# q and k of the Gram stage from high and low parts: three fp32r matmuls in place of one fp32 matmul

**Trace summary.** How to read it: one execution, slowest core, us unless ns; L and a number is a source line. 1 busy time by engine, 2 the same in 40 slices (tenths; PEclk the granted TensorE clock), 3 DMA queues, 4 the chain that set the end, 5 groups by cost and what they waited for, 6 DMA issues and landing times. The chain is left out here.

```text
span 11068.6 us, 167308 instructions
## 1 busy us (share of the span) xinstructions
PE 10325.9 (93%) x57564; PEld 7042.7 (64%) x57564; DVE 7937.7 (72%) x10976; ACT 5548.0 (50%) x9047; POOL 3710.7 (34%) x3206
## 2 busy tenths in 40 slices
PE   8989998999998999999999999997999899888888
PEld 3339994346665666666666666665888788734444
DVE  7771215874442777777777777777888788889999
ACT  6770003667775444444444444443555455566776
POOL 5660000258885000000000000001333566578887
PEclk9999999999998999999999999998999999999999
DMA  5553233589998777777777777773443333277776
GB/s 168 171 160 80 76 78 103 160 219 308 310 314 276 209 212 210 210 213 213 208 212 213 211 210 210 212 209 117 142 149 138 122 138 138 117 194 202 201 200 187
DMA packets 1329065, 2052.62 MB, mean 185 GB/s; under 512 B 92144, under 2 KB 1068400, under 8 KB 1274736
## 3 DMA queue, kind: packets, MB, share of 16 engines
q1 hardware_dynamic: 1328240, 2041.93, 63.8%
HBM read 1194.79 MB, written 779.67 MB: 178 GB/s over the span
## 5 line engine op out<-in xcount | busy, mean ns | idle before, releaser
L1597 DVE SCALAR_TENSOR_TENSOR conv_ffn()_acc<-conv_ffn()_t,all_w,conv_ffn()_acc 128x1024 f32<-128x1024 f32 x2048 | 2509.7, 1276 | 125.4 <-ACT conv_ffn()_acc L1537 125.4
L1461 PE MATMUL psum<-conv_ffn()_win,conv_ffn()_bands 120*96 120x256 f32 (+1 forms) x10496 | 2493.7, 385 | 0.0
L1461 PEld LDWEIGHTS psum<-conv_ffn()_win,conv_ffn()_bands 120*96 120x96 f32 (+1 forms) x10496 | 1703.7, 167 | 805.7 <-issue 367.0
L1941 POOL TENSOR_TENSOR line_attention(row,)_sq<-line_attention(row,)_ct 128x512 f32<-128x512 f32 x256 | 265.9, 1039 | 4737.2 <-ACT line_attention(row,)_ct L1881 4736.3
L648 PE MATMUL psum<-conv_qk,gram()_g 128*128 128x128 f32 x6144 | 756.0, 280 | 10.4 <-DMA gram()_g<-scratch_glob 10.4
L2301 POOL TENSOR_TENSOR ffn()_lo<-ffn()_z,ffn()_stack 64x512 fp32r<-64x512 f32 x512 | 677.9, 1324 | 250.0 <-POOL ffn()_xlo L2293 204.6
L648 PEld LDWEIGHTS psum<-conv_qk,gram()_g 128*128 128x128 f32 x6144 | 707.4, 192 | 29.2 <-DMA gram()_g<-scratch_glob 12.0
L1546 ACT ACTIVATE conv_ffn()_made<-psum 96x512 f32<-96x512 f32 (+1 forms) x576 | 342.5, 595 | 734.4 <-PE psum L1461 733.6
L676 DVE COPY gram()_qk<-psum 128x512 f32<-128x512 f32 x256 | 176.9, 691 | 722.2 <-PE psum L648 722.2
L1029 POOL TENSOR_TENSOR local_branch(True,)_y<-local_branch(True,)_xg,local_branch(True,)_r 128x512 f32<-128x512 f32 x128 | 162.4, 1268 | 1401.7 <-DVE local_branch(True,)_r L998 1401.7
L1472 PE MATMUL psum<-all_w,conv_ffn()_h 128*128 128x64 f32 x4096 | 519.0, 282 | 116.8 <-DVE conv_ffn()_h L1607 113.6
(11 more groups left out here) (316 smaller groups left out, 23046.2 us busy)
## 6 DMA issues: line engine op xcount, KB each, us to landing
scratch_t<-conv_ffn()_wide SPq DMA_DIRECT2D x256, 520.0 KB, 5.7
conv_ffn()_other<-scratch_d SPq DMA_DIRECT2D x128, 1024.0 KB, 11.7
conv_ffn()_zx<-scratch_z SPq DMA_DIRECT2D x256, 325.0 KB, 6.3
conv_ffn()_win<-scratch_t SPq DMA_DIRECT2D x640, 121.9 KB
conv_ffn()_win<-scratch_t SPq DMA_DIRECT2D x576, 128.0 KB
scratch_z<-project_out()_z SPq DMA_DIRECT2D x128, 520.0 KB, 6.4
conv_ffn()_zy<-scratch_z SPq DMA_DIRECT2D x128, 520.0 KB, 8.6
gram()_g<-scratch_glob SPq DMA_DIRECT2D x256, 258.0 KB, 3.9
```

The costliest lines, as they stand in the source:

```text
L1461: last = pe.matmul(ps_toe[p % 2][0:size, W * j:W * j + W], bands_sb[0:count * rows, at + size * dx:at + size * dx + size], win_sb[0:count ...
L1597: dve.scalar_tensor_tensor(acc, window(s, o, t), w("dw3")[:, t:t + 1], acc, ALU.mult, ALU.add).then_inc(s_tap, 1)
```

**Starting point.**

| what | value |
|---|---|
| median time of 3 runs | 11060.07 us (11054.78 to 11075.61) |
| time of the profiled execution, and its span | 11070.48 us, 11068.6 us |
| Gram stage, first to last matmul of L648 | 836.9 to 1731.6 us |
| busy there, of 894.7 us: PE, PEld, DVE, ACT | 894.70, 846.76, 177.56, 0.00 us |
| granted TensorE clock there, and in the whole program | 1.00, 0.98 |
| DMA share and rate there | 0.30, 76 GB/s |

**Computes.**

```python
x = x + _sgsa(_layernorm(x, ln1_w, ln1_b), ...)        # x: (4, 64, 256, 256) fp32
# in _sgsa:
proj = _conv1x1(x, in_proj_w)
local, glob = jnp.split(proj, 2, axis=1)               # glob: (4, 32, 256, 256)
qkv = _dwconv(_conv1x1(glob, qkv_w), qkv_dw)           # 1x1 conv, then 3x3 depthwise
q, k, v = jnp.split(qkv, 3, axis=1)
q, k, v = (hd(q), hd(k), hd(v))                        # (b, 4 heads, 8, 65536)
q, k = (l2n(q), l2n(k))
attn = jnp.einsum('bhcn,bhdn->bhcd', q, k) * temperature[None]
# top-k mask, softmax, times v, out projection; then a gated conv FFN with an 8x8 FFT,
# then layer 1: linear attention along rows and along columns, and an MLP
```

**Change tried.** The group of pixels and the matrix are each split in two fp32r tensors: the high part is a copy to fp32r on ScalarE, the low part is the difference of the value and its high part on VectorE. Each matmul of the convolution becomes three: high by low, high by high, low by high, all into the same place of PSUM. VectorE splits two groups ahead of the one in work. The products are left in fp32. The load of a group now waits for the low part of the group three before it.

```diff
--- before.py
+++ after.py
@@ -617,10 +617,13 @@
     n_units = n_groups * n_bank
     units = per_image * n_bank
     g_sb = sb("g", [P, NG, PAIRS, GP])
+    ghi_sb, glo_sb = [sb(n, [P, NG, PAIRS, GP], F32R) for n in ("ghi", "glo")]
+    whi_sb, wlo_sb = [sb(n, [P, 3, P], F32R) for n in ("whi", "wlo")]
     qk_sb = sb("qk", [P, NQ, 4, P])
     odd_sb = sb("odd", [64, B, 64])
     g_in = Slots(k.sem, "g", NG, per=2)
-    s_qk, s_qkc, s_gram, s_kept = [k.sem(n) for n in ("qk", "qkc", "gram", "kept")]
+    s_whi, s_wlo, s_hi, s_lo, s_qk, s_qkc, s_gram, s_kept = [
+        k.sem(n) for n in ("whi", "wlo", "hi", "lo", "qk", "qkc", "gram", "kept")]
     glob = k.dram["glob"]
     ps_gram = k.banks[NB:NB + 2]
 
@@ -628,8 +631,8 @@
         @block.sync
         def _(sp):
             for s in range(n_groups):
-                if n_bank * (s - NG + 1) > 0:
-                    sp.wait_ge(s_qk, n_bank * (s - NG + 1))
+                if s >= NG:
+                    sp.wait_ge(s_lo, s - NG + 1)
                 for m in range(2):
                     sp.dma_start(g_sb[C * m:C * m + C, s % NG, :, :].rearrange("p r x -> p (r x)"),
                                  row_pairs(glob, s, per_image, PAIRS, GP, m)).then_inc(g_in.sem_of(s), 16)
@@ -638,15 +641,18 @@
         def _(pe):
             def conv(u):
                 s = u // n_bank
-                pe.wait_ge(g_in.sem_of(s), g_in.count(s))
+                pe.wait_ge(s_lo, s + 1)
                 if u - NB + 1 > 0:
                     pe.wait_ge(s_qkc, u - NB + 1)
                 for g in range(4):
                     px = (u % n_bank) * 4 + g
                     row, col = px * P // W, px * P % W
+                    out = k.banks[u % NB][:, P * g:P * g + P]
                     for dx in range(3):
-                        last = pe.matmul(k.banks[u % NB][:, P * g:P * g + P], g_sb[:, s % NG, row, col + dx:col + dx + P],
-                                         k.conv_qk[:, dx, :], start=(dx == 0), stop=(dx == 2))
+                        hi, lo = [t[:, s % NG, row, col + dx:col + dx + P] for t in (ghi_sb, glo_sb)]
+                        pe.matmul(out, hi, wlo_sb[:, dx, :], start=(dx == 0), stop=False)
+                        pe.matmul(out, hi, whi_sb[:, dx, :], start=False, stop=False)
+                        last = pe.matmul(out, lo, whi_sb[:, dx, :], start=False, stop=(dx == 2))
                 last.then_inc(s_qk, 1)
 
             def products(u):
@@ -661,14 +667,31 @@
                         last = pe.matmul(ps_gram[b % 2][half, 0:C], qk_sb[:, u % NQ, g, half], qk_sb[:, u % NQ, g, half],
                                          start=(v == 0 and g == 0), stop=(v == units - 1 and g == 3))
                 last.then_inc(s_gram, 1)
+            pe.wait_ge(s_wlo, 1)
             for t in range(n_units + 2):
                 if t >= 2:
                     products(t - 2)
                 if t < n_units:
                     conv(t)
 
+        @block.scalar
+        def _(act):
+            act.activation(whi_sb[:, :, :], k.conv_qk[:, :, :], ACT.Copy).then_inc(s_whi, 1)
+            for s in range(n_groups):
+                act.wait_ge(g_in.sem_of(s), g_in.count(s))
+                if s >= NG:
+                    act.wait_ge(s_qk, n_bank * (s - NG + 1))
+                act.activation(ghi_sb[:, s % NG, :, :], g_sb[:, s % NG, :, :], ACT.Copy).then_inc(s_hi, 1)
+
         @block.vector
         def _(dve):
+            def low(s):
+                dve.wait_ge(s_hi, s + 1)
+                if s >= NG:
+                    dve.wait_ge(s_qk, n_bank * (s - NG + 1))
+                dve.tensor_tensor(glo_sb[:, s % NG, :, :], g_sb[:, s % NG, :, :], ghi_sb[:, s % NG, :, :].bitcast(F32),
+                                  ALU.subtract).then_inc(s_lo, 1)
+
             def copy(u):
                 dve.wait_ge(s_qk, u + 1)
                 if u - NQ + 1 > 0:
@@ -682,11 +705,17 @@
                     dve.wait_ge(s_gram, u + 1)
                     dve.tensor_copy(k.gram[:, b, :], ps_gram[b % 2][0:64, 0:64])
                     dve.tensor_copy(odd_sb[:, b, :], ps_gram[b % 2][64:P, 0:C]).then_inc(s_kept, 1)
+            dve.wait_ge(s_whi, 1)
+            dve.tensor_tensor(wlo_sb[:, :, :], k.conv_qk[:, :, :], whi_sb[:, :, :].bitcast(F32), ALU.subtract).then_inc(s_wlo, 1)
+            low(0)
+            low(1)
             for t in range(n_units + 3):
                 if t >= 3:
                     keep(t - 3)
                 if t < n_units:
                     copy(t)
+                if t % n_bank == 0 and t // n_bank + 2 < n_groups:
+                    low(t // n_bank + 2)
             dve.wait_ge(s_kept, B)
             dve.tensor_tensor(k.gram[:, :, :], k.gram[:, :, :], odd_sb[:, :, :], ALU.add)
 
```

**Outcome.** The edit cost 12.6% of the run time.

The changed kernel takes 12464.65 us (median; 12454.32 to 12478.29), the kernel before 11067.84 us in the same measurement: ratio 1.1259, 95% interval 1.1234 to 1.1284, or 1397 us more. The profiled execution of the changed kernel has a span of 12452.3 us.

A forecast was written before the change was run, and what follows sets the result against it. TensorE was taken to bound the Gram stage: 36 x 0.114 = 4.10 us a unit for 2.87, over 256 units 315 us, splits some 3 us once; in all about +300 us, so 11360 us, range 11300 to 11430.

The forecast's parts named there:

- the direction: Whole kernel: the change makes it slower, given a chance of 0.89, against faster 0.09 and same 0.02.
- the size: Whole kernel: about +300 us in all, for a predicted time of 11360 us.
- The load as the floor of a record: Gram-stage convolution on TensorE: loading 128 weight columns sets each record's cost at some 0.114 us; fp32r gives no relief.
- the sum: Gram-stage convolution: 36 x 0.114 = 4.10 us a unit in place of 2.87, so 315 us more over 256 units.
- the step that failed: Gram-stage convolution: every fp32r record of a unit priced at 0.114 us, with no clock level named.
- a worse case near 12540 us: Gram-stage convolution: fp32r at 128 columns runs as many passes as fp32, 36 x 0.240 us; no chance of its own.
- The other side: Gram-stage convolution: loads hide behind the stream, 36 x 0.060 = 2.16 us a unit, kernel near 10880 us; faster had 0.09.
- The splits: Gram stage, VectorE: an estimated 1.4 us for two units, off the path, adding some 3 us once before the first matmul.

**Why the direction was right and the size wrong by a factor of nearly five.**

**The main cause.** The changed kernel is 1397 us slower (12464.65 against 11067.84 us) mostly because TensorE ran its whole Gram stage at the half clock. It enters the stage at 0.50, as the kernel before does, and the new stream of matmuls never raises it. With 12 fp32 matmuls of 512 columns put ahead of that same stream, the clock was 1.00 for all of it and the kernel took 11454.55 us, 1.0317 times the kernel before instead of 1.1259 times.

**The two parts.** A unit of the stage (there are 256) took 3.49 us before, 4.77 us in the new form at the full clock (with 40 such fp32 matmuls ahead of it), and (3125.9 - 856.9)/255 = 8.90 us in the new form as measured. The extra weight loads cost (4.77 - 3.49) x 256 = 328 us and the clock (8.90 - 4.77) x 256 = 1057 us. Together that is 1385 us of the 1394 us by which the end of the stage moved (1733.7 to 3128.0 us).

**The load as the floor of a record: right.** The forecast took from a stage with 64 moving columns that the load of 128 columns of weights sets a record (one matmul instruction in the profile) at 0.114 us, and that fp32r loads no faster than fp32. At the full clock the records came every 0.112 us, and every 0.061 us when the stationary side was cut to 64 columns and the moving side left as it was. The Trainium skill, "TensorE: Matmul & The Clock Gate", section "LDWEIGHTS (loading the stationary operand)", gives a load as its columns divided by 1.2, in ns; an estimate by it is 107 ns for 128 columns and 53 ns for 64. The spacing of the records at the full clock agrees with that within some 8 ns, and their load rows, which overlap, are longer. The Trainium skill, "TensorE: Matmul & The Clock Gate", section "Weight-path perf modes — Fast Weight Load (FWL) and DoubleRow", asks for an input that is not FP32 for fast weight loads; the fp32r loads here show no such speed, at the full clock they last 192 ns as those of fp32 do. In the terms of the sum, 36 records at 0.114 us and the 0.62 us that the products took before make 4.72 us a unit; at the full clock it was 4.77 us.

**The clock: the step that failed.** The sum, 36 x 0.114 us a unit, priced every record at the full clock, and no condition of it named the clock. The mean of the stage, 1.00, hid what the trace of the kernel before shows at its start: 0.50 from 832 to 840 us, and 1.00 only after the fp32 matmuls had run for some us. That this recovery would come with the new stream as well was taken for granted. It did not: at 0.50 a record took 0.213 us instead of 0.112. With one of the three passes, high by high, read as fp32 and the other two left in fp32r, the clock rose from the same start and the kernel took 11749.27 us, although it had 12 more records a unit.

**A stream without gaps is not enough.** In the changed kernel TensorE was busy for all 400 of the 400 us from 1100 to 1500 us and the clock was 0.50; the fp32 stream of before had come to 1.00 within 8 us. The Trainium skill, "TensorE: Matmul & The Clock Gate", section "What's actually happening", has the half rate as the default and activity as what releases it; the 0.50 before the first matmul and the rise of the fp32 stream agree. In the section "HAM oscillation — how this bites in real kernels" of the same page of the Trainium skill the rule is to have no long idle gaps. The new stream had none and stayed at 0.50, so here the measurement decides.

**The nearest number was for a false reason.** The forecast named a worse case near 12540 us, that fp32r of 128 columns runs as many passes as fp32, 0.240 us a matmul. The measured time is close to it by luck, and a reader of the time alone would call it confirmed. Three runs say otherwise: the kernel before with each fp32 matmul made as two of 64 moving columns, without any fp32r, also stayed at 0.50 (13113.77 us); the fp32r matmuls behind a burst of 40 fp32 ones, at the full clock, needed 0.112 us each; and with 64 stationary columns in place of 128 they needed 0.061 us. The other side, loads hidden behind a single pass and a faster kernel, needed records of 0.060 us; that happened with the 64 stationary columns only, where half of the pixels are left out (10931.23 us).

**The splits: right.** They were forecast off the path but for some 3 us at the start. The low part took 1.22 us on VectorE and the high part 1.06 us on ScalarE for two units; TensorE's first matmul came 4.5 us later than before (841.4 for 836.9 us). Some 2 us of that the stage ahead already brought in this execution, the rest is the first two splits, and TensorE never waited for a split again.

**What stays open.** What makes one stream raise the clock and another not is not shown. It was seen on five streams only (raised: fp32 as before, one of the three passes in fp32, 64 stationary columns; not raised: the new one, fp32 in halves of 64 moving columns), and how few matmuls would do as a burst was not searched. Each experiment but the burst of 12 was run once; the differences that the argument rests on are hundreds of us. Whether the new stream would also keep the full clock across a later stall was not tried; the stage has none.

**What to carry to other kernels.**

Read the granted clock in the first microseconds of a stage, not its mean: if the stage begins at the half level, its new stream has to raise it, and short matmuls that each need a 128-column weight load may not do so however gapless they are. If the product of records and price fits only at double the price, look at the clock before blaming the data type, and test with a short burst of long matmuls ahead of the stream. Splitting one fp32 matmul of 128 moving columns into three fp32r ones triples its matmuls but also takes its records from 2 to 3, each at the price of its load. With 128-column loads at the full clock that is 3 x 0.112 us against 2 x 0.120 us, a loss. An estimate for 512 moving columns comes out the other way: in the stage `project_out` of the kernel before fp32r matmuls of that width start 0.234 us apart, and the fp32 records of the burst took 0.42 us, so 3 x 0.234 = 0.70 us stand against 2 x 0.42 = 0.84 us. So look for the split to pay where the moving side is wide, enough that the stream and not the load sets the record; no run here made such a change.

**What the runs showed of the hardware that was not expected.**

The granted clock has a memory of what ran before: one and the same stream of fp32r matmuls ran 2280 us at 0.50 and, behind 12 fp32 matmuls of 512 columns, over 1200 us at 1.00. The fp32 stream in halves of 64 moving columns did the same (0.50 alone and 1.00 behind 40 such matmuls, 11.45 and 6.10 us a unit), so it needs no fp32r operands. Adding work made the program faster twice: by about 1010 us with 12 useless matmuls (12464.65 to 11454.55 us, on two chips whose kernel before differs by 34 us the other way) and by 715 us (to 11749.27 us) with one of the three passes in fp32.
